# Transposing normalised inputs and attention output by DMA in place of TensorE, in a graph-attention layer

## The chip, the cores and the metric

The kernel runs on one core of a Trainium2 chip. The metric is device time in microseconds: the median of three runs, and beside it one profiled execution, of which the trace shows a span from the first to the last instruction. Engines are named as in the profile: PE is TensorE, PEld its weight loads, DVE VectorE, ACT ScalarE, POOL GpSimd, SP SyncE, and a q behind a name is the engine's instruction queue.

## The reference

`x` is 64 graphs of 128 nodes with 256 features, `adj` 64 adjacency matrices of 128 x 128, all float32. There are eight heads of 32.

```python
normed = _layernorm(hidden, g1, b1)
q = (normed @ Wq + bq).reshape(B, N, H, Hd).transpose(0, 2, 1, 3)     # k, v alike
logits = jnp.einsum('bhnd,bhmd->bhnm', q, k) / math.sqrt(Hd)
logits = logits + (2.0 * adj - 1.0)
weights = jax.nn.softmax(logits, axis=-1)
weights = weights * (0.25 + 0.75 * adj)
weights = weights / jnp.maximum(weights.sum(axis=-1, keepdims=True), 1e-06)
attended = jnp.einsum('bhnm,bhmd->bhnd', weights, v)
hidden = hidden + attended.transpose(0, 2, 1, 3).reshape(B, N, D) @ Wo + bo
h2 = _layernorm(hidden, g2, b2)
ff = jax.nn.gelu(h2 @ Wf1 + bf1, approximate=False) @ Wf2 + bf2
return hidden + ff
```

## The kernel before

A unit is four graphs (U = 4, 512 nodes), and there are 16 units. The nodes of a graph lie on the 128 partitions; all 64 graphs stay in SBUF (`hid`). Every float32 operand of a product is split into two float16 halves, `hi` by a copy with a cast and `lo` by a subtraction, and each product is three products of halves (hi x hi, hi x lo, lo x hi).

A unit goes through these steps. Statistics (`stats`, `aggregate` on VectorE) and `inv_std` on GpSimd give mean and scale; `normalise` on ScalarE writes `nrm[k]`, where k is 0 for the first norm and 1 for the second. `norm_transposes` (line 591) turns `nrm[k]` on TensorE: two pieces of four float32 transposes each, into one PSUM bank per piece. `norm_hi` on ScalarE (L368) and `norm_lo` on VectorE (L937) read the bank and write the halves `nT[k]`, features on partitions. `qk_piece` (four, six matmuls of 512 columns each) and `val_piece` (two, twelve of 256) project, `qk_hi_part`, `qk_lo_part` and others split again. `rough_logits`, `maximum`, `shift_transposes`, `rows_of_shift` and `logits` give the shifted logits for two graphs at a time; `add_adjacency`, `exp_of` and `weighted` the weights; `p_hi_part` and `p_lo_part` (GpSimd) their halves; `mix_values` (four, one per graph) the products with the values; `denominator`, `reciprocal` and `attended` the attention output `att`. `att_transposes` (L664) turns two graphs of `att` on TensorE, `att_hi` (ScalarE) and `att_lo` (VectorE) split it, and `project`, `residual` follow. After the second norm come eight `ff1_piece` (six matmuls of 512 columns), `gelu`, `h_hi_part` (ScalarE), `h_lo_part` (GpSimd), and eight quarters of `ff2_piece` (twelve matmuls of 256 columns), then `finish` (VectorE), which counts `out_ready`, and `store`.

Each engine runs an order that is written out by hand in its function `iteration(i)`: the steps of units i - 3 to i - 7 stand interleaved, so that in the steady part TensorE always has work of several units. `steady` runs the first eight iterations unrolled, then a hardware loop, then the rest unrolled. Waits are semaphore counts ahead of the instruction. PSUM is small: three banks `flex` go round between all these pieces, so that a piece often waits until another engine has emptied its bank. `nT[k]` has one buffer per norm. `table_of` reloads ScalarE's function table twice per unit, for exp and for GELU. `tick` is an addition on one column of VectorE that stands between dependent instructions. SP issues the loads of `x` and `adj` and the stores, in the order of its own `iteration`; ScalarE's queue only loads four weights at the start.

## Time and profile before

| | us |
|---|---|
| median of three runs (711.3 to 712.23) | 712.2 |
| the profiled execution | 711.93 |
| its span | 710.1 |
| TensorE busy | 676.6 |
| ScalarE, VectorE, GpSimd busy | 527.1, 516.9, 461.9 |

The profile has one page and several views of the trace. In the chain of waits each row is a stretch of the chain of work that ended last: what comes off such a row comes off the time, as far as nothing else takes its place. In a view by windows a row gives each engine's busy time in one stretch. In a view by groups a row gives instructions of one line and shape: the count, the busy time and mean duration, and the idle time of the engine ahead of them with what ended it. TensorE's instructions overlap, so that steps in the chain of waits, and not the durations of single matmuls, tell what one costs.

### The profile page before, as it was taken

The numbers are of one execution on the slowest core, as the hardware profiler recorded it, in microseconds if no ns is written. First come the engines' busy times: TensorE is split into PE (matmuls) and PEld (weight loads), VectorE is DVE, ScalarE is ACT, GpSimd is POOL, SyncE is SP. The second block draws the span as 40 slices with busy tenths as digits, with TensorE's granted clock in tenths as the row PEclk, the third lists the DMA queues.
The fourth block names the chain that finished last, engine by engine and source line by source line (L and its number), as shares of the span: only waits on it lengthen the run. The fifth ranks groups of instructions, "written<-read, shape, count | busy, mean of one in ns | idle before, by whom it ended". The sixth has DMA issues, their size and how long they took to land.

```text
span 710.1 us, 20514 instructions
## 1 busy us (share of the span) xinstructions
PE 676.6 (95%) x8596; PEld 486.2 (68%) x8596; DVE 516.9 (73%) x939; ACT 527.1 (74%) x845; POOL 461.9 (65%) x393
## 2 busy tenths in 40 slices
PE   4688799999999999999999999999999999999996
PEld 3366568686776868676776867677686767768665
DVE  4698977787777778777777878677787777778410
ACT  3576795978779597877959688786969778687662
POOL 2154797676758667675867767686876757476841
PEclk9988999999999999999999999999999999999999
DMA  8311010010101010010101001010000000000000
GB/s 228 115 38 47 1 47 31 26 36 17 47 30 44 30 41 18 15 44 30 44 30 44 15 16 47 31 47 31 17 20 15 29 17 17 31 2 32 1 30 31
DMA packets 31165, 25.41 MB, mean 36 GB/s; under 512 B 3840, under 2 KB 30848, under 8 KB 31104
## 3 DMA queue, kind: packets, MB, share of 16 engines
q1 hardware_dynamic: 30016, 23.48, 10.6%
q8 instruction: 47, 0.77, 0.4%
q10 hardware_dynamic: 1088, 1.05, 0.4%
q14 instruction: 14, 0.11, 0.1%
HBM read 16.13 MB, written 8.39 MB: 35 GB/s over the span
## 4 chain that ended last, share of the span: by engine, by line
PE 90%; DVE 5%; DMA 1%; ACT 1%; SPq 1%; issue 1%; POOL 0%; POOLq 0%; DVEq 0%
PE flex L564 46%; PE flex L690 23%; PE mixed L564 5%; PE flex L591 4%; PE logit L642 3%; PE flex L664 2%; PE mixed L657 2%; PE logit L634 2%; DVE shift L950 1%; DMA hid<-in_x 1%; PE logit L622 1%; PE flex L596 1%; DVE p L960 1%; DVE e L955 1%; PE mixed L552 0%
## 5 line engine op out<-in xcount | busy, mean ns | idle before, releaser
L286 POOL TENSOR_TENSOR p_lo<-p,p_hi 128x1024 f16<-128x1024 f32 x64 | 140.2, 2192 | 102.5 <-ACT p_hi L393 102.5
L289 POOL TENSOR_TENSOR h_lo<-h,h_hi 128x512 f16<-128x512 f32 x128 | 146.1, 1162 | 30.5 <-ACT h_hi L403 29.9
L690 PE MATMUL flex<-wf_hi,h_hi 128*128 128x256 f16 x512 | 139.7, 273 | 3.5 <-POOL h_lo L289 2.8
L690 PE MATMUL flex<-wf_hi,h_lo 128*128 128x256 f16 x512 | 139.6, 273 | 0.0
L690 PE MATMUL flex<-wf_lo,h_hi 128*128 128x256 f16 x512 | 139.5, 273 | 0.0
L955 DVE TENSOR_TENSOR e<-logit,adjT 128x1024 f32<-128x1024 f32 x64 | 76.6, 1219 | 41.6 <-PE logit L642 41.6
L564 PE MATMUL flex<-nT_hi,wf_hi 128*128 128x512 f16 x256 | 97.1, 379 | 0.0
L564 PE MATMUL flex<-nT_hi,wf_lo 128*128 128x512 f16 x256 | 97.0, 379 | 0.0
L564 PE MATMUL flex<-nT_lo,wf_hi 128*128 128x512 f16 x256 | 97.0, 379 | 0.0
L399 ACT ACTIVATE h<-flex,bias_folded 128x512 f32<-128x512 f32 x128 | 87.2, 681 | 7.6 <-PE flex L564 7.5
L950 DVE TENSOR_REDUCE shift<-logit 128x16 bf16<-128x2048 f32 x32 | 73.2, 2287 | 14.1 <-PE logit L622 14.0
L393 ACT ACTIVATE p_hi<-p 128x1024 f16<-128x1024 f32 x64 | 67.4, 1053 | 18.4 <-DVE p L960 18.4
L403 ACT ACTIVATE h_hi<-h 128x512 f16<-128x512 f32 x128 | 79.8, 623 | 1.3
L960 DVE TENSOR_TENSOR p<-e,weight 128x1024 f32<-128x1024 f32 x64 | 79.3, 1239 | 0.0
L363 ACT ACTIVATE nrm<-hid,offset,rstd 128x256 f32<-128x256 f32 (+1 forms) x128 | 67.6, 589 | 9.2 <-POOL offset L270 7.2
L390 ACT ACTIVATE e<-e 128x1024 f32<-128x1024 f32 x64 | 66.9, 1048 | 1.2 <-DVE e L955 1.2
L379 ACT ACTIVATE qT<-flex,bias_folded 128x512 f16<-128x512 f32 x32 | 21.9, 684 | 49.9 <-PE flex L564 49.9
L276 POOL TENSOR_TENSOR hid<-hid,bf_row 128x1024 f32<-128x1024 f32 (+1 forms) x16 | 39.3, 2454 | 30.0 <-ACT nrm L363 30.0
L368 ACT ACTIVATE nT_hi<-flex 128x512 f16<-128x512 f32 x64 | 34.7, 590 | 31.0 <-PE flex L591 31.0
L690 PEld LDWEIGHTS flex<-wf_hi,h_hi 128*128 128x128 f16 x512 | 50.1, 98 | 11.1 <-POOL h_lo L289 3.3
L276 POOL TENSOR_TENSOR hid<-hid,bo_row 128x1024 f32<-128x1024 f32 (+1 forms) x16 | 38.2, 2385 | 25.4 <-ACT nrm L363 25.4
L690 PEld LDWEIGHTS flex<-wf_hi,h_lo 128*128 128x128 f16 x512 | 50.1, 98 | 5.8
(123 smaller groups left out, 1711.7 us busy)
## 6 DMA issues: line engine op xcount, KB each, us to landing
hid<-in_x SPq DMA_DIRECT2D x16, 512.0 KB, 4.6
out<-hid SPq DMA_DIRECT2D x32, 256.0 KB, 2.2
adj_sb<-in_adj SPq DMA_DIRECT2D x16, 256.0 KB, 3.0
h_hi<-in_L_gnn_Wf SPq DMA_DIRECT2D x1, 1024.0 KB, 6.5
h_lo<-in_L_gnn_Wf SPq DMA_DIRECT2D x1, 1024.0 KB, 9.0
h<-in_L_gnn_Wq ACTq DMA_DIRECT2D x1, 256.0 KB, 4.4
h<-in_L_gnn_Wk ACTq DMA_DIRECT2D x1, 256.0 KB, 5.5
h<-in_L_gnn_Wv ACTq DMA_DIRECT2D x1, 256.0 KB, 5.9
```

Of the source, the lines that this page charges most:

```text
L276: pool.tensor_tensor(h, h, row[:, :].unsqueeze(1).to_broadcast([P, U, D]), ALU.add)\
L286: pool.tensor_tensor(p_lo[s][:, :], p32[s][:, :], p_hi[s][:, :], ALU.subtract).then_inc(p_lo_ready, 1)
L289: pool.tensor_tensor(h_lo[:, f, :], h32[:, f % 4, :], h_hi[:, f, :], ALU.subtract).then_inc(h_lo_pool, 1)
L363: ins = act.activation(nrm[k][:, j, :], hid[:, bass.ds(u * U + j, 1), :].rearrange("p a n -> p (a n)"), ACT.Identity, bias=offset[k][:, j: ...
L393: act.activation(p_hi[j % 2][:, :], p32[j % 2][:, :], ACT.Copy).then_inc(p_hi_ready, 1)
L399: act.activation(h32[:, f % 4, :], of[:, :], ACT.Gelu, bias=bias_folded[:, 4 + f:5 + f], scale=1.0 / WS).then_inc(gelu_done, 1)
L403: act.activation(h_hi[:, f, :], h32[:, f % 4, :], ACT.Copy).then_inc(h_hi_ready, 1)
L564: mm = pe.matmul(dst, lhs, rhs, start=(n == 0), stop=(n == len(pairs) - 1))
L690: mm = pe.matmul(dst[:, jj * D:(jj + 1) * D], lhs, rhs, start=(f == 0 and n == 0), stop=(f == FC - 1 and n == 2))
L950: dve.tensor_reduce(shift[:, :].rearrange("p (r x) -> p r x", x=HD)[:, :, 0:2 * DC], logit[:, :].rearrange("p (r s q) -> p r s q", r=HC, q ...
L955: dve.tensor_tensor(e32[j][:, :].rearrange("p (r c q) -> p r c q", r=HC, c=DC), logit_of(j % 2), adjT[:, j, :].unsqueeze(1).unsqueeze(1).t ...
L960: dve.tensor_tensor(p32[j % 2][:, :].rearrange("p (h q) -> p h q", q=P), e32[j][:, :].rearrange("p (h q) -> p h q", q=P), weight[:, j, :]. ...
```

## The change

The halves are now made before the transposition. `norm_hi` reads `nrm[k]` from SBUF and writes the high halves, two graphs at a time, to `n16[k][0]`; `norm_lo` subtracts and writes `n16[k][1]`. For the first norm GpSimd does the first two graphs and VectorE the others, for the second norm VectorE does both. `att_hi` and `att_lo` do the same from `att` to `a16`, pair 0 on GpSimd and pair 1 on VectorE; `a16` has one buffer for both pairs. DMAs with `transpose=True` on SP's queue then write `nT[k]` (`norm_T`: 128 x 1024 float16, four per unit) and `aT` (`att_T`: 128 x 512 float16, four per unit). `norm_transposes` and `att_transposes` are gone from TensorE. `nT[k]` is laid out graph by graph, so the moving operand of `qk_piece` and `ff1_piece` is four runs of 128 columns, 256 columns apart.

All engines' orders are written anew: `opening` and `closing` are lists of steps with constants, and between them a hardware loop runs `iteration(i)` for i from 9 to 15. The closing leaves out the last two reloads of the exp table. `tick` becomes a reciprocal and stands only in the loop. On VectorE `norm_lo` of the second norm's second half stands directly ahead of `finish` of a unit's second half; in the opening, statistics of the first units stand ahead of the low halves of the weights. In GpSimd's list `att_lo` follows the fourth `p_lo_part` of a unit, and `norm_lo(0, ...)` waits for the previous unit's `nT_ready`. ScalarE's `att_hi` of pair 1 waits for `aT_ready` of pair 0, ahead of `gelu` 4 to 7; VectorE's `att_lo` of pair 1 waits likewise, ahead of `add_adjacency`.

The core of the diff, with the loop bodies of SP and TensorE:

```diff
-        nT = [(sb(f"nT_hi{k}", [P, DC, T], F16), sb(f"nT_lo{k}", [P, DC, T], F16)) for k in range(2)]
+        n16 = [(sb(f"n_hi{k}", [P, U, D], F16), sb(f"n_lo{k}", [P, U, D], F16)) for k in range(2)]
+        nT = [(sb(f"nT_hi{k}", [P, U, DC, N], F16), sb(f"nT_lo{k}", [P, U, DC, N], F16)) for k in range(2)]
...
-        aT_hi, aT_lo = sb("aT_hi", [P, DC, 2 * N], F16), sb("aT_lo", [P, DC, 2 * N], F16)
+        a16 = sb("a_hi", [P, 2, D], F16), sb("a_lo", [P, 2, D], F16)
+        aT = [(sb(f"aT_hi{p}", [P, 2, DC, N], F16), sb(f"aT_lo{p}", [P, 2, DC, N], F16)) for p in range(2)]
...
+            def norm_T(k, u, part):
+                sp.dma_start(nT[k][part][:, :, :, :].rearrange("p j c t -> p (j c) t"),
+                             n16[k][part][:, :, :].rearrange("p j d -> p (j d)"), transpose=True)\
+                    .then_inc(nT_ready[k][part], 16)
+
+            def att_T(u, pr, part):
+                sp.dma_start(aT[pr][part][:, :, :, :].rearrange("p j c t -> p (j c) t"),
+                             a16[part][:, :, :].rearrange("p j d -> p (j d)"), transpose=True)\
+                    .then_inc(aT_ready[part], 16)
...
+                sp.wait_ge(out_ready, i * 2 - 12)
+                store(i - 7, 1)
+                norm_T(1, i - 6, 0)
+                norm_T(1, i - 6, 1)
+                sp.wait_ge(att_T_hi, i * 2 - 9)
+                sp.nop(nofuse=True)
+                att_T(i - 5, 0, 0)
+                sp.wait_ge(att_lo_pool, i - 4)
+                sp.nop(nofuse=True)
+                att_T(i - 5, 0, 1)
+                sp.wait_ge(adj_T, i - 3)
+                load_adj(i - 3)
+                sp.wait_ge(att_T_hi, i * 2 - 8)
+                sp.nop(nofuse=True)
+                att_T(i - 5, 1, 0)
+                sp.wait_ge(att_lo_ready, i - 4)
+                sp.nop(nofuse=True)
+                att_T(i - 5, 1, 1)
+                load_x(i)
+                sp.wait_ge(out_ready, i * 2 - 11)
+                store(i - 6, 0)
+                norm_T(0, i - 3, 0)
+                norm_T(0, i - 3, 1)
...
+                sp.wait_ge(out_ready, 30)
+                store(14, 1)
+                norm_T(1, 15, 0)
+                norm_T(1, 15, 1)
...
+            def norm_lo(k, u, half):
+                js = slice(2 * half, 2 * half + 2)
+                pool.tensor_tensor(n16[k][1][:, js, :], nrm[k][:, js, :], n16[k][0][:, js, :], ALU.subtract)\
+                    .then_inc(norm_lo_pool[k], 1)
+
+            def att_lo(u, pr):
+                pool.tensor_tensor(a16[1][:, :, :], att[:, 2 * pr:2 * pr + 2, :], a16[0][:, :, :], ALU.subtract)\
+                    .then_inc(att_lo_pool, 1)
...
-            def norm_hi(k, u, c, of):
-                act.activation(nT[k][0][:, c, :], of[:, :], ACT.Copy).then_inc(norm_T_hi[k], 1)
+            def norm_hi(k, u, half):
+                js = slice(2 * half, 2 * half + 2)
+                act.activation(n16[k][0][:, js, :], nrm[k][:, js, :], ACT.Copy).then_inc(norm_hi_ready[k], 1)
...
-            def att_hi(u, pr, of):
-                act.activation(aT_hi[:, :, :].rearrange("p c t -> p (c t)"), of[:, :], ACT.Copy).then_inc(att_T_hi, 1)
+            def att_hi(u, pr):
+                act.activation(a16[0][:, :, :], att[:, 2 * pr:2 * pr + 2, :], ACT.Copy).then_inc(att_T_hi, 1)
...
-            def norm_transposes(k, u, c, dst):
-                for j in range(U):
-                    mm = pe.transpose(dst[:, j * P:(j + 1) * P], nrm[k][:, j, c * P:(c + 1) * P], ident[:, :])
-                mm.then_inc(norm_T[k], 1)
...
-                accumulate(dst[:, :], products([(w_hi[:, c, cols], w_lo[:, c, cols], n_hi[:, c, :], n_lo[:, c, :])
+                accumulate(dst[:, :].rearrange("p (j t) -> p j t", t=N), products([(w_hi[:, c, cols], w_lo[:, c, cols], n_hi[:, :, c, :], n_lo[:, :, c, :])
...
-            def att_transposes(u, pr, dst):
-                for c in range(DC):
-                    for jj in range(2):
-                        mm = pe.transpose(dst[:, (c * 2 + jj) * P:(c * 2 + jj + 1) * P],
-                                          att[:, 2 * pr + jj, c * P:(c + 1) * P], ident[:, :])
-                mm.then_inc(att_T, 1)
...
+                pe.wait_ge(att_ready, i * 4 - 23)
+                pe.wait_ge(p_lo_ready, i * 4 - 22)
+                mix_values(i - 6, 1)
+                qk_piece(i - 5, 2, flex[1])
+                pe.wait_ge(qk_lo, i * 4 - 19)
+                qk_piece(i - 5, 3, flex[0])
+                pe.wait_ge(att_ready, i * 4 - 22)
+                pe.wait_ge(val_lo, i * 2 - 10)
+                mix_values(i - 6, 2)
+                pe.wait_ge(nT_ready[1][1], i * 16 - 96)
+                pe.wait_ge(nT_ready[1][0], i * 16 - 96)
+                ff1_piece(i - 7, 0, flex[2])
+                pe.wait_ge(qk_hi, i * 4 - 16)
+                rough_logits(i - 5, 0)
+                pe.wait_ge(qk_lo, i * 4 - 17)
+                ff1_piece(i - 7, 1, flex[1])
+                pe.wait_ge(gelu_done, i * 8 - 55)
+                ff1_piece(i - 7, 2, flex[2])
+                pe.wait_ge(gelu_done, i * 8 - 54)
+                ff1_piece(i - 7, 3, flex[1])
+                pe.wait_ge(gelu_done, i * 8 - 53)
+                val_piece(i - 5, 0, flex[2])
+                pe.wait_ge(gelu_done, i * 8 - 52)
+                pe.wait_ge(adj_loaded, i * 16 - 64)
+                adj_transposes(i - 5, flex[1])
+                pe.wait_ge(att_ready, i * 4 - 21)
+                pe.wait_ge(p_lo_ready, i * 4 - 20)
+                mix_values(i - 6, 3)
+                shift_transposes(i - 5, 0)
+                pe.wait_ge(qk_lo, i * 4 - 16)
+                ff1_piece(i - 7, 4, flex[0])
+                pe.wait_ge(shift_rows_ready, i * 2 - 9)
+                logits(i - 5, 0)
+                pe.wait_ge(weight_ready, i - 4)
+                ff1_piece(i - 7, 5, flex[1])
+                pe.wait_ge(val_sum, i * 2 - 9)
+                ff1_piece(i - 7, 6, flex[2])
+                pe.wait_ge(gelu_done, i * 8 - 51)
+                pe.wait_ge(aT_ready[1], i * 32 - 176)
+                project(i - 6, 0, flex[0])
+                pe.wait_ge(gelu_done, i * 8 - 50)
+                ff1_piece(i - 7, 7, flex[1])
+                pe.wait_ge(logit_moved, i * 4 - 18)
+                rough_logits(i - 5, 1)
+                pe.wait_ge(gelu_done, i * 8 - 49)
+                pe.wait_ge(aT_ready[0], i * 32 - 160)
+                pe.wait_ge(aT_ready[1], i * 32 - 160)
+                project(i - 6, 1, flex[2])
+                pe.wait_ge(resid_done, i * 2 - 11)
+                val_piece(i - 5, 1, flex[0])
+                pe.wait_ge(gelu_done, i * 8 - 48)
+                ff2_piece(i - 7, 0, 0, flex[1])
+                pe.wait_ge(shift_ready, i * 2 - 8)
+                shift_transposes(i - 5, 1)
+                pe.wait_ge(h_lo_pool, i * 8 - 48)
+                ff2_piece(i - 7, 0, 1, flex[1])
+                ff2_piece(i - 7, 0, 2, flex[1])
+                ff2_piece(i - 7, 0, 3, flex[1])
+                pe.wait_ge(shift_rows_ready, i * 2 - 8)
+                logits(i - 5, 1)
+                pe.wait_ge(resid_done, i * 2 - 10)
+                ff2_piece(i - 7, 1, 0, flex[2])
+                ff2_piece(i - 7, 1, 1, flex[2])
+                pe.wait_ge(p_lo_ready, i * 4 - 19)
+                mix_values(i - 5, 0)
+                ff2_piece(i - 7, 1, 2, flex[2])
+                ff2_piece(i - 7, 1, 3, flex[2])
+                pe.wait_ge(nT_ready[0][1], i * 16 - 48)
+                pe.wait_ge(nT_ready[0][0], i * 16 - 48)
+                qk_piece(i - 4, 0, flex[0])
+                pe.wait_ge(out_ready, i * 2 - 12)
+                qk_piece(i - 4, 1, flex[2])
...
-                dve.tensor_tensor(tick_out[:, :], quarter[:, :], quarter[:, :], ALU.add)
+                dve.reciprocal(tick_out[:, :], quarter[:, :])
...
-            def norm_lo(k, u, c, of):
-                dve.tensor_tensor(nT[k][1][:, c, :], of[:, :], nT[k][0][:, c, :], ALU.subtract)\
-                    .then_inc(norm_T_lo[k], 1)
+            def norm_lo(k, u, half):
+                js = slice(2 * half, 2 * half + 2)
+                dve.tensor_tensor(n16[k][1][:, js, :], nrm[k][:, js, :], n16[k][0][:, js, :], ALU.subtract)\
+                    .then_inc(norm_lo_ready[k], 1)
...
-            def att_lo(u, pr, of):
-                dve.tensor_tensor(aT_lo[:, :, :].rearrange("p c t -> p (c t)"), of[:, :],
-                                  aT_hi[:, :, :].rearrange("p c t -> p (c t)"), ALU.subtract).then_inc(att_T_lo, 1)
+            def att_lo(u, pr):
+                dve.tensor_tensor(a16[1][:, :, :], att[:, 2 * pr:2 * pr + 2, :], a16[0][:, :, :], ALU.subtract)\
+                    .then_inc(att_lo_ready, 1)
```

## Rows read from the trace of the kernel before

**Rows 1.** The page, part 1: busy us, share of span, instructions per engine.

```profile
PE 676.6 (95%) x8596; PEld 486.2 (68%) x8596; DVE 516.9 (73%) x939; ACT 527.1 (74%) x845; POOL 461.9 (65%) x393
```

**Rows 2.** Busy time by windows: stretch, length, engines, clock, DMA share, GB/s.

```profile
60.00:80.00 20.00, 15.13 (x269) 12.64 (x266) 17.43 (x34) 12.46 (x20) 9.93 (x9) 0.79 0.14 41
...
355.00:396.00 41.00, 40.95 (x535) 29.51 (x534) 31.43 (x58) 32.08 (x53) 28.55 (x24) 1.00 0.10 32
...
628.00:711.00 83.00, 74.78 (x804) 54.60 (x802) 34.62 (x68) 50.12 (x79) 45.07 (x39) 1.00 0.06 21
```

**Rows 3.** Chain of waits, whole span: start us, us, what.

```profile
19.68 4.98 PE flex L564 x12
...
80.53 6.65 PE flex L564 x36
...
613.32 6.51 PE flex L564 x36
```

**Rows 4.** Chain of waits from 355 to 397 us, parts of one period.

```profile
359.56 0.06 PE logit L627
...
362.27 0.34 PE logit L634 x16
362.61 0.67 PE logit L642 x48
363.28 1.02 PE flex L591 x8
364.30 2.62 PE flex L690 x24
366.92 0.59 PE mixed L564 x24
367.51 0.18 PE mixed L657 x8
...
380.83 0.44 PE flex L664 x4
...
382.05 1.32 PE flex L564 x6
...
389.56 0.59 PE flex L664 x4
```

**Rows 5.** Groups by form, ScalarE, VectorE and GpSimd.

```profile
L368 ACT ACTIVATE nT_hi<-flex 128x512 f16<-128x512 f32 x64 | 34.7, 590 | 31.0 <-PE flex L591 31.0
...
L403 ACT ACTIVATE h_hi<-h 128x512 f16<-128x512 f32 x128 | 79.8, 623 | 1.3
...
L937 DVE TENSOR_TENSOR nT_lo<-flex,nT_hi 128x512 f16<-128x512 f32 x64 | 42.0, 679 | 3.0 <-ACT nT_hi L368 3.0
...
L924 DVE TENSOR_TENSOR tick_out<-quarter 128x1 f32<-128x1 f32 x48 | 24.1, 502 | 1.6
...
L990 DVE SCALAR_TENSOR_TENSOR hid<-flex,hid 128x512 f32<-128x512 f32 x20 | 13.7, 687 | 28.0 <-PE flex L690 27.4
...
L289 POOL TENSOR_TENSOR h_lo<-h,h_hi 128x512 f16<-128x512 f32 x128 | 146.1, 1162 | 30.5 <-ACT h_hi L403 29.9
```

**Rows 6.** VectorE's instructions in time, 355 to 396.5 us: start, us, what.

```profile
355.06 0.16 DVE L924 TENSOR_TENSOR tick_out<-quarter 128x1 f32<-128x1 f32 x1
...
385.64 0.79 DVE L924 TENSOR_TENSOR tick_out<-quarter 128x1 f32<-128x1 f32 x1
```

**Rows 7.** The page, part 6: DMA issues, KB each, median us to landing.

```profile
hid<-in_x SPq DMA_DIRECT2D x16, 512.0 KB, 4.6
out<-hid SPq DMA_DIRECT2D x32, 256.0 KB, 2.2
adj_sb<-in_adj SPq DMA_DIRECT2D x16, 256.0 KB, 3.0
```

**Rows 8.** One line's instructions, the stores' issue on SP: duration ns min/median/max.

```profile
L204 SPq DMA_DIRECT2D out<-hid x32: 380/381/397, 115.2 to 707.6; - x32
```

**Rows 9.** Chain of waits from 628 to 711 us.

```profile
669.56 1.28 ACT L359
```

More of the change, by code:

```diff
@@ L147, in gnn_layer @@
         bias_added = [sem(f"bias_added{k}") for k in range(2)]
-        norm_T = [sem(f"norm_T{k}") for k in range(2)]
-        norm_T_hi = [sem(f"norm_T_hi{k}") for k in range(2)]
-        norm_T_lo = [sem(f"norm_T_lo{k}") for k in range(2)]
+        norm_hi_ready = [sem(f"norm_hi_ready{k}") for k in range(2)]
+        norm_lo_ready = [sem(f"norm_lo_ready{k}") for k in range(2)]
+        norm_lo_pool = [sem(f"norm_lo_pool{k}") for k in range(2)]
+        nT_ready = [[sem(f"nT_{part}_ready{k}") for part in ("hi", "lo")] for k in range(2)]
         adj_T, adjT_ready, weight_ready = sem("adj_T"), sem("adjT_ready"), sem("weight_ready")
@@ L165, in gnn_layer @@
         block = ctx.enter_context(nc.Block())
-        def past(engine, semaphore, value):
-            if not (isinstance(value, int) and value <= 0):
-                engine.wait_ge(semaphore, value)
-        def live(u):
-            return not isinstance(u, int) or 0 <= u < UNITS
-        def first(u):
-            return isinstance(u, int) and u == 0
-        def early(u):
-            return isinstance(u, int) and u < 3
-        def steady(engine, iteration):
-            for i in range(LEAD + 1):
-                iteration(i)
-            with engine.Fori(LEAD + 1, UNITS - 2) as i:
-                iteration(i)
-            for i in range(UNITS - 2, UNITS + LEAD):
-                iteration(i)
         @block.sync
@@ L231, in _ @@
             sp.dma_start(raw_f2, Wf2.rearrange("(c p) n -> p c n", p=P)).then_inc(w_loaded[5], 16)
-            def iteration(i):
-                if live(i - 7):
-                    sp.wait_ge(out_ready, i * 2 - 12)
-                    store(i - 7, 1)
-                if live(i - 3):
-                    past(sp, adj_T, i - 3)
-                    if not first(i - 3):
-                        load_adj(i - 3)
-                if live(i):
-                    past(sp, x_loaded, i * 16)
-                    if not early(i):
-                        load_x(i)
-                if live(i - 6):
-                    sp.wait_ge(out_ready, i * 2 - 11)
-                    store(i - 6, 0)
@@ L250, in _ @@
+            opening()
+            with sp.Fori(FROM, UPTO) as i:
+                iteration(i)
+            closing()
             sp.wait_ge(stored, 16 * (B // 2))
@@ L343, in _ @@
+            opening()
+            with pool.Fori(FROM, UPTO) as i:
+                iteration(i)
+            closing()
         @block.scalar
@@ L548, in _ @@
+            opening()
+            with act.Fori(FROM, UPTO) as i:
+                iteration(i)
+            closing()
         @block.tensor
@@ L876, in _ @@
+            opening()
+            with pe.Fori(FROM, UPTO) as i:
+                iteration(i)
+            closing()
         @block.vector
@@ L1140 @@
+            opening()
+            with dve.Fori(FROM, UPTO) as i:
+                iteration(i)
+            closing()
 _INS = ["x", "adj"] + ["L0_gnn_" + n for n in (
```

3460 lines of the change are left out of this document (2943 added, 517 removed).

## The prediction

> **What bounds the kernel now.** I read the page's busy times first: TensorE is busy for 95% of the span and no other engine passes 74% [rows 1]. A share over the whole span mixes stages, so the second view is busy time by stretches: from 355 to 396 us TensorE is busy for 40.95 of 41.00 us, with ScalarE at 32.1, VectorE at 31.4 and GpSimd at 28.6; from 60 to 80 us it is busy for 15.1 of 20 at a granted clock of 0.79, and over the last 83 us for 74.8 [rows 2]. Third, the chain that ended last: the projection of unit 2 starts at 80.53 and that of unit 15 at 613.32 [rows 3], so thirteen periods take 532.8 us, 41.0 each, and inside a period the chain is TensorE and nothing else [rows 4]. What leaves TensorE in the steady part therefore shortens the time one for one, as long as what replaces it arrives in time. Before 80 us and at the end it is the latency of a chain over several engines.
>
> **What the change takes from TensorE.** A period of the chain holds two sets of eight float32 transposes of normalised inputs at 1.02 us (helper `norm_transposes`, L591; one stands, the other is at 395.71) and two sets of four of the attention output at 0.44 and 0.59 us (`att_transposes`, L664) [rows 4]: 3.07 us. The new period is 41.0 - 3.07 = 37.9 us, and thirteen of them give 39.9 us. After 613 us the same sets stand in the chain twice (inputs) and four times (attention): 2 x 1.02 + 2 x 0.44 + 2 x 0.59 = 4.1 us.
>
> **What the other engines get.** ScalarE keeps its four plus two halvings per unit, from SBUF instead of PSUM: 623 ns (`h_hi`) against 590 (`nT_hi`) [rows 5], +0.2 us, so 32.3 of 37.9. VectorE gives one low half of the inputs and one of the attention output to GpSimd: -2 x 0.68 [rows 5]. GpSimd does them at 1.16 us (same form as `h_lo`) [rows 5]: 30.9 of 37.9. No engine's sum reaches the period. VectorE's low halves now read two SBUF operands. The row that speaks on this is the one-column `tick`, which reads SBUF twice: 0.16 us in one place and 0.79 in another [rows 6], 502 ns on average [rows 5], though its size never changes. So such an instruction can be held up by 0.6 us; by what, the rows don't say. `norm_lo` of the second norm stands directly ahead of `finish` on VectorE, and TensorE's second piece of the next projection waits for that `finish`: 0 to 0.6 us per unit, of which I take 0.3, as the average of the row lies in the middle: 13 x 0.3 = +3.9 us. The rows that fall away on VectorE, and the cheaper tick, are off the chain and cost or give nothing.
>
> **The moving operand** of the projection and of the first feed-forward layer becomes four runs of 128 columns. Below: nothing. Above: as if it were four matmuls of 128 columns at 0.06 us (L627 [rows 4]), 0.24 against 1.32 / 6 = 0.22 us, +0.02 for each of 72 per unit, 1.6 us per unit. I take nothing, as the number of columns is the same and 0.06 is the step of a lone matmul with a weight load of its own.
>
> **The DMAs are the open price.** No row shows a transposing DMA. A unit needs four of 256 KB (`norm_T`, both norms, both halves) and four of 128 KB, all on SP's queue, in the order that the diff writes out. Bounds per 256 KB: a store of that size lands 2.2 us after issue, the adjacency load, also 256 KB, 3.0, and 512 KB of x 4.6 [rows 7]; SP needs 0.38 us for an issue [rows 8]. The pair that matters stands behind a store. If the three overlap: 3 x 0.38 + 3.0 = 4.1 us (3.3 with 2.2); if each waits for the one before: 0.38 + 2T, so 6.4 with T = 3.0 and 9.6 with T = 4.6. I take 4.1: the adjacency load has the same size and nearly the same short runs.
>
> What covers the pairs: `norm_T(0)` starts behind `out_ready` and the first store of a unit, and the next projection waits for it. Between lie the logits (0.34 + 0.67), twice 24 matmuls of the second feed-forward layer (2.62 each) and one `mix_values` (0.59 + 0.18) [rows 4], 7.0 us, less `finish` at 0.69 [rows 5] and two steps of 0.05: **6.2 us of cover**. `norm_T(1)` starts behind the second store; TensorE does four projection pieces (1.32 each) and two `mix_values` (0.77) ahead of `ff1_piece`: 6.8 less 0.8, **6.0 us of cover**. With 4.1 both are hidden; beyond the cover every us is paid in every unit. `att_T` of the first pair follows the last `p_lo` and `att_lo` (1.16) on GpSimd, while TensorE does `mix_values` (0.77), three `ff1_piece` (1.32 each) and logits (1.0): 4.5 us of cover. For the second pair TensorE adds another `project`, `ff1_piece` and rough logits, 3.0 us, against about 2.1 us of `attended`, halving and low half: 5.8 us. Transfers of 128 KB by the rows above fit in both.
>
> The new waits, and who stands behind them. SP: whatever is late at `out_ready` delays both transposes and all of `att_T` behind them. ScalarE: `att_hi` of the second pair waits for the first pair's transpose (its buffer is single); behind it wait GELU 4 to 7, and TensorE's first feed-forward pieces on their banks. VectorE: `att_lo` waits likewise, behind it `add_adjacency`, which the second half's rough logits need. GpSimd: `norm_lo(0)` waits for the previous unit's transpose; behind it are the last `p_lo` and all `h_lo`. With transposes of 3 us all of these are old when reached; I take zero.
>
> One rule speaks against the change: the Trainium skill, "VectorE: DVE Perf Modes", The three transpose paths, gives 1309 ns for a 128x128 block through the DMA and 390 on TensorE; the trace has 1.02 / 8 = 0.13 us on TensorE [rows 4], so the 390 is not this kernel's. By those 1309 ns in series the 48 blocks of a unit would be an estimated 63 us, and the kernel far slower. The Trainium skill, "DMA: Bandwidth & Descriptors", Latency and other measured facts, gives 261 GB/s for transposes, by which 256 KB would be an estimated 1.0 us of transfer and hidden. No run here shows either.
>
> **Start and end.** At the start the first projection (19.68 us [rows 3]) now waits for two DMAs in place of two sets of cold transposes and two evacuations; statistics go ahead of the weights on VectorE, so I take zero. Below: VectorE, at 17.4 of 20 us before 80 us [rows 2], loses some 2 us in each of the first units, and with the earlier statistics that is up to -8. Above: two DMAs of 4.6 us in series in place of two steps of a microsecond, +8. At the end `norm_T(1, 15)` stands on SP behind `out_ready` 30 and a store, so TensorE runs dry after unit 14's last piece: 0.8 + 3 x 0.38 + 3.0 = 5.0 us (10.4 in series). The closing drops the two reloads of the exp table in units 14 and 15: 1.28 us [rows 9] each, ahead of the last `h_hi` that the second layer waits for: -2.6 us.
>
> **Sum.** The profiled execution took 711.9 us (span 710.1 and 1.8 around it; the median of the runs is 712.2). 711.9 - 39.9 - 4.1 + 3.9 + 5.0 - 2.6 = **674.2 us**.
>
> **Rivals.**
> (a) *Small waits that return.* The pair at 6.4 us leaves 0.2 + 0.4 us per unit, VectorE's low halves wait 0.6 instead of 0.3: 13 x (0.6 + 0.3) = 12 us, so 686; with a late start of 8 us 694. For it: the cover is only 1.5 times my value, and three engines in a period of 37.9 us stand at 79 to 85%. Against: in the period before TensorE did not idle with them at 70 to 78%.
> (b) *The strided operand costs.* 1.6 us x 13 + 3 = 24 us: 698. Against: columns and weight loads are as before.
> (c) *Slower: the transposes run in series and last.* The mechanism is the one queue: each transpose waits for the one before, at 4.6 us each the pair takes 9.6, TensorE stands 3.4 us ahead of the projection and 3.6 ahead of the feed-forward, in each unit. 13 x (7.0 - 3.07) = +51.1 us, and the end is at its 10.4: 711.9 + 51.1 - 4.1 + 10.4 - 2.6 = **767 us**. It decides at a sum of waits of 3.07, a pair of 7.6 us, that is 3.6 us per transpose in series. For it: nothing in the trace bounds a transpose, and the pairs stand late on the queue. Against: plain DMAs of that size land in 2.2 to 3.0 us. The 1309 ns of the Trainium skill's page would lead to this rival, further on.
>
> **Chances.** Forecast 0.52 (661 to 684), (a) 0.22, (b) 0.06, (c) 0.17, a tie of (a) and (c) within 0.2% of before 0.03. A measurement of this kernel tells about 0.2% from no change. Faster 0.80, same 0.03, slower 0.17. The range leaves out (c) and the tie: from 661 (start -8, no wait on VectorE, pair at 3.3) to 706 ((b) with a late start of 8).
>
> **What would show it.** Right: periods of 37.9 us, both transposing lines gone from TensorE, its busy share over 98% in the middle, transposes landing within 3 us of issue. Wrong: a wait of the first projection piece or of `ff1_piece` 0 on a DMA (a or c by size), L564 rows with 512 columns over 0.22 us apart (b), TensorE waiting for `finish` (VectorE's share of a).

## The result and the profile after

The changed kernel takes **699.6 us** (median of 4 runs, 698.7 to 702.3) where the kernel before takes 712.2: ratio 0.983, interval 0.980 to 0.986. The forecast was 674.2 in a range of 661 to 706. The sign is right and the time lies in the range, but of the 38 us forecast only 12.6 came. The profiled execution took 698.7 us, its span is 696.9.

To see where the rest went, the span is cut at two marks that both kernels have: `finish` of the first half of unit 0 and of unit 13 on VectorE. VectorE's instructions in time, first of the kernel before, then of the changed kernel (start, us, instruction):

```profile
114.46 0.68 DVE L990 SCALAR_TENSOR_TENSOR hid<-flex,hid 128x512 f32<-128x512 f32 x1
...
645.27 0.68 DVE L990 SCALAR_TENSOR_TENSOR hid<-flex,hid 128x512 f32<-128x512 f32 x1
```

```profile
122.94 0.69 DVE L2843 SCALAR_TENSOR_TENSOR hid<-flex,hid 128x512 f32<-128x512 f32 x1 [0.44 <-PE flex L1996]
...
621.58 0.69 DVE L2843 SCALAR_TENSOR_TENSOR hid<-flex,hid 128x512 f32<-128x512 f32 x1 [0.50 <-PE flex L1996]
```

| stretch | before | after | difference | forecast |
|---|---|---|---|---|
| start, to the first mark | 114.5 | 122.9 | +8.5 | 0 |
| thirteen periods | 530.8 (40.83 each) | 498.6 (38.36 each) | -32.2 | -36.0 |
| from the second mark to the end of the span | 64.8 | 75.3 | +10.5 | -1.7 |

The periods came nearly as forecast; 19 us were given back at the two ends. The forecast counted its thirteen periods from the projection of unit 2 to that of unit 15 (80 to 613 us), some 32 us ahead of these marks, so its zero at the start and its -1.7 at the end hold for these stretches to within about 2 us.

**The middle.** The page, part 1, of the changed kernel (answers to [rows 1]), and busy time by windows (stretch, length, engines, clock, DMA share, GB/s; answers to [rows 2]):

```profile
PE 640.2 (92%) x8212; PEld 444.3 (64%) x8212; DVE 518.5 (74%) x880; ACT 535.3 (77%) x837; POOL 530.1 (76%) x425
```

```profile
273.00:311.00 38.00, 38.00 (x512) 26.66 (x510) 31.83 (x56) 32.94 (x53) 32.86 (x27) 1.00 0.33 76
```

TensorE has 36 us less work, and over 38 us of the middle it is busy for every microsecond; a period there is now 38.1 long.

**The start.** Chain of waits, beginning of the span (start, us, what); the first projection was at 19.68 before [rows 3]:

```profile
17.52 3.78 SPq L183
...
21.46 4.35 DMA nT_lo<-n_lo
25.82 0.05 issue
25.86 7.59 PE flex L1883 x24
```

The first transposing DMA keeps SP for 3.78 us, the second lands 4.35 us after its issue. When they are issued, 2.5 MB of loads are still under way on the same queue: the feed-forward's two weight matrices of 1 MB each and x(3). Later in the opening the chain runs through GpSimd and another transpose, which it never did before:

```profile
66.91 1.12 POOL a_lo L521
...
68.10 4.38 DMA aT_lo<-a_lo
...
101.34 2.36 POOL hid L503
...
106.94 1.29 PE flex L1883 x6
```

**The end.** Chain of waits from 628 us:

```profile
628.73 0.70 DVE hid L2843
...
629.45 0.38 SPq L194
...
629.87 1.28 SPq L183
...
631.19 4.95 DMA nT_lo<-n_lo
...
636.19 7.90 PE flex L1883 x24
...
665.94 3.14 DMA nT_lo<-n_lo
...
669.21 4.18 PE flex L1883 x12
```

Twice the chain leaves TensorE for `finish`, store, two issues and a landing: 628.73 to 636.19 ahead of unit 14's feed-forward (7.5 us) and 663.45 to 669.21 ahead of unit 15's (5.8 us). In the second TensorE stands idle. In the first it still does two `mix_values` of unit 15, which wait for VectorE and GpSimd, and only the last 2.68 us go to the tile; its instructions in time, with the idle time ahead of each and what ended it:

```profile
629.81 0.19 PE L1883 MATMUL mixed<-v_hi,p_hi 128*128 128x33 f16 x1 [1.12 <-DVE att L2826]
...
632.48 0.19 PE L1883 MATMUL mixed<-v_hi,p_hi 128*128 128x33 f16 x1 [1.72 <-POOL v_lo L508]
...
636.19 0.61 PE L1883 MATMUL flex<-nT_hi,wf_hi 128*128 128x512 f16 x1 [2.68 <-DMA nT_lo<-n_lo]
```

What follows is slow as well: 24 matmuls of 512 columns take 7.90 us and 12 take 4.18, where six take 1.32 in the steady part [rows 4], so 5.3 and 2.6 would be due. The windows say why (the number after the five engines is the granted clock):

```profile
628.70:636.20 7.50, 2.00 (x65) 1.86 (x66) 4.37 (x9) 4.87 (x7) 7.08 (x4) 0.66 0.80 125
636.20:640.50 4.30, 4.30 (x11) 1.55 (x12) 0.00 (x0) 1.32 (x2) 2.72 (x3) 0.50 0.10 20
...
663.40:669.20 5.80, 0.01 (x1) 0.02 (x1) 0.69 (x1) 0.00 (x0) 0.00 (x0) 0.96 0.62 136
669.20:673.40 4.20, 4.19 (x13) 1.62 (x14) 0.00 (x0) 1.32 (x2) 0.01 (x1) 0.65 0.00 0
```

After a stretch with TensorE busy for 2.0 of 7.5 us the clock is at 0.50, which is the lower level, 1.2 GHz; after 5.8 us of standing it is 0.65, a mean of both levels. An uncovered wait thus costs the time that TensorE stands, and here 2.6 and 1.5 us behind it, 4.1 together.

### The profile page after: what moved, and what is told of

It reads as the page before. It is cut to its first block, busy times and chain, and to the rows that moved or that the text cites. A ratio compares the mean times of both kernels' runs of the same rounds, so it can differ in the third digit from the quotient of the medians.

```text
span 696.9 us, 19969 instructions
## 1 busy us (share of the span) xinstructions
PE 640.2 (92%) x8212; PEld 444.3 (64%) x8212; DVE 518.5 (74%) x880; ACT 535.3 (77%) x837; POOL 530.1 (76%) x425
## 4 chain that ended last, share of the span: by engine, by line
PE 43%; POOL 26%; issue 14%; DMA 6%; ACT 4%; DVE 3%; SPq 3%; POOLq 0%; DVEq 0%
PE flex L1883 23%; PE flex L1996 13%; POOL h_lo L525 7%; POOL p_lo L513 6%; DMA nT_lo<-n_lo 4%; POOL v_lo L508 3%; POOL rstd L494 2%; POOL hid L503 2%; PE mixed L1883 2%; POOL minus_mean L491 2%; POOL var_eps L492 2%; SPq L183 1%; DMA hid<-in_x 1%; PE logit L1956 1%; POOL n_lo L517 1%
## 5 line engine op out<-in xcount | busy, mean ns | idle before, releaser
L513 POOL TENSOR_TENSOR p_lo<-p,p_hi 128x1024 f16<-128x1024 f32 x64 | 142.0, 2219 | 63.9 <-ACT p_hi L950 63.9
L1883 PE MATMUL flex<-nT_hi,wf_hi 128*128 128x512 f16 x256 | 99.0, 387 | 10.2 <-DMA nT_lo<-n_lo 10.1
L1883 PE MATMUL flex<-nT_hi,wf_lo 128*128 128x512 f16 x256 | 98.5, 385 | 0.0
L1883 PE MATMUL flex<-nT_lo,wf_hi 128*128 128x512 f16 x256 | 98.5, 385 | 0.0
L2813 DVE TENSOR_TENSOR p<-e,weight 128x1024 f32<-128x1024 f32 x64 | 86.4, 1370 | 4.0 <-ACT e L947 4.0
L919 ACT ACTIVATE nrm<-hid,offset,rstd 128x256 f32<-128x256 f32 (+1 forms) x128 | 69.1, 588 | 19.3 <-POOL offset L497 15.4
L1883 PE MATMUL mixed<-v_hi,p_hi 128*128 128x33 f16 x512 | 45.6, 178 | 14.9 <-POOL p_lo L513 9.8
L2790 DVE TENSOR_TENSOR n_lo<-nrm,n_hi 128x512 f16<-128x512 f32 x48 | 53.3, 1110 | 4.2 <-ACT n_hi L925 3.4
L2780 DVE BATCH_NORM_STATS2 bn<-hid 128x6 f32<-128x256 f32 (+1 forms) x128 | 47.6, 413 | 11.8 <-DMA hid<-in_x 11.2
L1883 PEld LDWEIGHTS mixed<-v_hi,p_hi 128*128 128x128 f16 x512 | 41.4, 96 | 20.4 <-POOL p_lo L513 8.3
```

Source lines behind the costliest of these rows:

```text
L513: pool.tensor_tensor(p_lo[s][:, :], p32[s][:, :], p_hi[s][:, :], ALU.subtract).then_inc(p_lo_ready, 1)
L919: ins = act.activation(nrm[k][:, j, :], hid[:, bass.ds(u * U + j, 1), :].rearrange("p a n -> p (a n)"), ACT.Identity, bias=offset[k][:, j: ...
L1883: mm = pe.matmul(dst, lhs, rhs, start=(n == 0), stop=(n == len(pairs) - 1))
L2813: dve.tensor_tensor(p32[j % 2][:, :].rearrange("p (h q) -> p h q", q=P), e32[j][:, :].rearrange("p (h q) -> p h q", q=P), weight[:, j, :]. ...
```

## The experiments

All start from the changed kernel; `both_ends`, the sum of two of them, is the start of three more. Marks are those of the profiled execution; from one execution to another of the same opening the first mark moves by about 2 us (122.9, 120.6 in `tail_early`).

| kernel | median us | ratio to before (interval) | first mark | a period | second mark to end |
|---|---|---|---|---|---|
| before | 712.2 | 1 | 114.5 | 40.83 | 64.8 |
| changed | 699.6 | 0.983 (0.980 to 0.986) | 122.9 | 38.36 | 75.3 |
| tail_early | 690.0 | 0.969 (0.967 to 0.971) | 120.6 | 38.35 | 66.6 |
| all_early | 686.7 | 0.964 (0.962 to 0.966) | 122.4 | 38.19 | 65.6 |
| start_first | 693.2 | 0.973 (0.971 to 0.975) | 117.7 | 38.37 | 75.1 |
| both_ends | 680.2 | 0.955 (0.953 to 0.957) | 117.5 | 38.21 | 66.0 |
| gpsimd_light | 696.1 | 0.978 (0.976 to 0.980) | 119.5 | 38.43 | 75.4 |
| light_opening | 678.3 | 0.952 (0.950 to 0.954) | 113.9 | 38.17 | 66.8 |
| gpsimd_first | 684.3 | 0.961 (0.959 to 0.963) | 118.1 | 38.17 | 66.8 |
| plain_copies | 689.4 | 0.968 (0.966 to 0.970) | 120.2 | 38.20 | 70.3 |
| both_plain | 676.6 | 0.951 (0.949 to 0.953) | 113.4 | 38.17 | 65.3 |
| tensor_dummies | 735.2 | 1.033 (1.031 to 1.035) | 123.9 | 40.91 | 77.6 |
| ff2_two_products | 687.2 | 0.965 (0.962 to 0.967) | 121.4 | 37.89 | 71.3 |
| two_products_light | 684.5 | 0.962 (0.960 to 0.963) | 118.7 | 37.80 | 70.3 |

### The end: tail_early

```diff
+                sp.wait_ge(ff1_done, 112)
+                sp.nop(nofuse=True)
+                sp.wait_ge(norm_hi_ready[1], 30)
+                sp.nop(nofuse=True)
+                norm_T(1, 14, 0)
+                sp.wait_ge(norm_lo_ready[1], 30)
+                sp.nop(nofuse=True)
+                norm_T(1, 14, 1)
                 sp.wait_ge(out_ready, 27)
                 store(13, 0)
                 sp.wait_ge(out_ready, 28)
                 store(13, 1)
-                norm_T(1, 14, 0)
-                norm_T(1, 14, 1)
...
+                pe.wait_ge(out_ready, 28)
                 ff1_piece(14, 0, flex[2])
```

Unit 15 likewise.

> Only SP's order at the end is changed: the norm transposes of units 14 and 15 are issued on their own waits, ahead of the two stores. Theory (the end is lost because these two pairs stand behind finish and store with nothing left to cover them): in the changed kernel the low half of unit 14 ends at 628.6 and its tile lands at 636.2, that of unit 15 ends at 662.3 and lands at 669.2. With 1.3 us of issue and 3.1 us of landing right behind the low half they land at about 633.0 and 666.7, so 3.1 + 2.5 = 5.6 us less than the changed kernel's 699.6, that is 694 us (693 to 696). Rival (the low halves or the landing set this, not the place in the queue): 0 to 2 us, 698 to 700. By the prediction's own step, in which only unit 15 is uncovered: 2.5 us, 697.

690.0 us: 9.6 less than the changed kernel, more than expected; the stretch after the second mark falls by 8.7. Its chain of waits:

```profile
626.77 2.13 POOL p_lo L525
...
631.06 6.89 PE flex L1895 x24
...
656.54 3.30 DMA nT_lo<-n_lo
...
659.93 1.47 PE flex L1895 x6
```

Unit 14's tile is no longer what comes last (a `p_lo` on GpSimd is), and unit 15's chain now leads through the low half itself. Counted from the second mark, unit 14's feed-forward starts at 11.8 us instead of 14.6, nearly as expected (3.1 us earlier), and the wait ahead of unit 15's is some 3 us shorter. Most of the surplus of 3.1 us over the 5.6 is the clock: unit 14's 24 matmuls take 6.89 us instead of 7.90, and unit 15's first six take 1.47, where 12 took 4.18. The theory holds, and the prediction's view that only unit 15 is uncovered falls.

### Every period: all_early

```diff
                 load_x(i)
+                sp.wait_ge(val, i * 2 - 6)
+                sp.nop(nofuse=True)
+                sp.wait_ge(norm_hi_ready[0], i * 2 - 4)
+                sp.nop(nofuse=True)
+                norm_T(0, i - 3, 0)
+                sp.wait_ge(norm_lo_pool[0], i - 2)
+                sp.nop(nofuse=True)
+                sp.wait_ge(norm_lo_ready[0], i - 2)
+                sp.nop(nofuse=True)
+                norm_T(0, i - 3, 1)
                 sp.wait_ge(out_ready, i * 2 - 11)
                 store(i - 6, 0)
-                norm_T(0, i - 3, 0)
-                norm_T(0, i - 3, 1)
...
+                pe.wait_ge(val_sum, i * 2 - 8)
                 qk_piece(i - 4, 0, flex[0])
```

`norm_T(1, i - 6)` moves ahead of its store in the same way, and both do so in the straight code around the loop.

> As tail_early, and in every period both pairs of norm transposes are issued on their own waits ahead of the store they stood behind. Theory (the waits of TensorE for the low tile of about 4.4 us near 477, 516 and 593 us of the changed kernel come from that place in the queue, and the other periods hide the pair): the early periods stay at 38.1 to 38.2 us, the late ones come down to the same, 3 x 3 to 4 us, and with the end 5.6: 683 to 689 us. Rival (those waits are what other lateness, of GpSimd or VectorE, looks like, which falls on the next wait when one is removed): only the end's share, 692 to 696 us. If the transposes are hidden in no period: 13 x 4 us, 645 us.

686.7 us, inside the expectation. The periods in the loop were 38.1 and stay so: there the pair was hidden, as the prediction had it. The late ones, 38.3 to 39.1 us, come down to mostly 38.1; over the thirteen that is 13 x 0.17 = 2.2 us. A stretch among them by windows, in the changed kernel (first) and here (second):

```profile
463.00:502.00 39.00, 38.73 (x517) 27.34 (x515) 32.21 (x57) 33.71 (x54) 33.14 (x27) 1.00 0.33 62
```

```profile
463.00:502.00 39.00, 39.00 (x520) 27.61 (x519) 32.64 (x54) 33.34 (x53) 33.96 (x28) 1.00 0.30 67
```

### The start: start_first, then both together: both_ends

```diff
-            sp.wait_ge(x_loaded, 32)
-            load_x(2)
-            sp.dma_start(raw_f1, Wf1.rearrange("(c p) n -> p c n", p=P)).then_inc(w_loaded[4], 16)
-            sp.dma_start(raw_f2, Wf2.rearrange("(c p) n -> p c n", p=P)).then_inc(w_loaded[5], 16)
...
+                norm_T(0, 0, 1)
                 sp.wait_ge(x_loaded, 32)
+                load_x(2)
+                sp.dma_start(raw_f1, Wf1.rearrange("(c p) n -> p c n", p=P)).then_inc(w_loaded[4], 16)
                 sp.wait_ge(x_loaded, 48)
                 load_x(3)
...
+                sp.dma_start(raw_f2, Wf2.rearrange("(c p) n -> p c n", p=P)).then_inc(w_loaded[5], 16)
```

VectorE's and GpSimd's `norm_lo` of unit 0 also move ahead of the statistics that wait for x(2), and on VectorE the folding of the biases and the first `qk_lo_part` move ahead of those of x(2) and x(3).

> The loads of x(2), x(3), Wf1 and Wf2 are issued behind the first pair of transposes, and the low halves of unit 0 are made ahead of what waits for x(2). Theory (the start is lost because the first pair stands behind 2.5 MB of loads, which took it from 17.52 to 25.8 us, where its low half could be ready at about 16.5): first projection at about 21 instead of 25.86, and the 4.8 us carry through: 694.8 us (693 to 697). Rival 1 (3.78 us of issue and 4.35 us to landing belong to the first transposes as such): first projection at about 23, 697 us. Rival 2 (the weights of the feed-forward that now come later, and GpSimd's chain in the opening, take the gain back before the first second product of the feed-forward, at 118.97 in the changed kernel): 699 to 701 us.

693.2 us, 6.5 less. Chain of waits:

```profile
16.21 3.12 DMA nT_lo<-n_lo
...
19.37 4.88 PE flex L1883 x11
```

The projection starts at 19.4, where it was before the change, 6.5 us earlier, and the first mark moves by 5.2 us. The first transposes as such are not the cause: ahead of the loads the first keeps SP for 1.34 us instead of 3.78, and the low half lands 3.12 us after its issue instead of 4.35. The rest of the 6.5 us is the pair's earlier issue, on SP's queue and, for its operands, in VectorE's and GpSimd's order; this run moved all three together, so their shares are not shown.

> all_early and start_first in one kernel. Theory (the two losses are apart in time and add up: first finish 5.2 us earlier as in start_first, periods of 38.2 us and the end of 62 us as in all_early): 686.6 - 5.3 = 681.3 us (680 to 683). Rival (GpSimd, which stands on the chain of all_early for 39% of its span, takes back what the start gives): 684 to 687 us.

680.2 us: the two gains add up. This version is 4.5% faster than the kernel before and 2.8% faster than the changed one. Against the kernel before, 3.0 us remain at the start and 1.2 at the end.

### What remains of the start: gpsimd_light, light_opening, gpsimd_first

```diff
-                pool.tensor_tensor(n16[k][1][:, js, :], nrm[k][:, js, :], n16[k][0][:, js, :], ALU.subtract)\
+                pool.tensor_tensor(n16[k][1][:, js, 0:2], nrm[k][:, js, 0:2], n16[k][0][:, js, 0:2], ALU.subtract)\
```

and `att_lo` likewise, in `gpsimd_light`; in `light_opening` the same on top of `both_ends`, in the opening alone.

> GpSimd's share of the new low halves (half of the norm ahead of the attention, one pair of the attention output) is cut to two columns a row, so 2.4 us per unit less on GpSimd and nothing on the other engines; the rest of those low halves stays zero. Theory (TensorE sets the period; GpSimd, full from 97 to 120 us, lengthens the opening only, and VectorE beside it): early periods 38.1 us as before, the opening 2 to 4 us shorter, 693 to 697 us. Rival 1 (GpSimd's load is what makes the late periods long as well): 688 to 692 us. Rival 2 (GpSimd sets every period): 13 x 2.4 us, below 670 us. If it costs nothing anywhere: 699 to 700 us.

> both_ends with GpSimd's share of the new low halves cut to two columns a row in the opening only (units 0 to 5 of the norm, 0 to 3 of the attention; those low halves are zero in the rest). Theory (these subtractions, about 1.2 us each on GpSimd and on its chain four times ahead of the first second product of the feed-forward, are what is left of the start): first finish 3 to 4 us earlier than the 117.5 us of both_ends, 676 to 677.5 us. Rival (the landing of the transposes, 4.2 and 4.7 us on that chain, and not GpSimd's work): under 1 us, 679.5 to 680.5 us.

`gpsimd_light` takes 696.1 us, 3.5 less, all of it ahead of the first mark; the periods don't get shorter (38.43), so GpSimd's amount of work doesn't set them. `light_opening` puts the first mark at 113.9 instead of 117.5, as the theory said; the median, 678.3, is only 1.9 us below `both_ends` and a little above the expectation.

`gpsimd_first` also starts from `both_ends`; it keeps all the work and changes its order. For unit 0 (for unit 1 the bias moves behind as well, and VectorE's and SP's waits follow):

```diff
-                inv_std(0, 3)
-                pool.wait_ge(nT_ready[0][1], 32)
-                norm_lo(0, 2, 0)
                 pool.wait_ge(p_hi_ready, 4)
                 p_lo_part(0, 3)
                 att_lo(0, 0)
+                inv_std(0, 3)
+                pool.wait_ge(nT_ready[0][1], 32)
+                norm_lo(0, 2, 0)
```

> both_ends with another order on GpSimd in the opening: for units 0 and 1 the low half of the fourth weighted graph and the attention's low half come ahead of the statistics, the norm's low half and the bias of later units. Theory (what is left of the start, first finish 117.5 against 114.5 us in the kernel before, is GpSimd's queue ahead of these two steps: 4.3 us of it ahead of the fourth low half of unit 0, 4.6 us ahead of that of unit 1 in both_ends): first finish 3 to 6 us earlier, 674 to 677 us. Rival (the steps moved behind, whose transposes feed the next unit, then come late by as much): 679 to 681 us.

684.3 us, 4 more than `both_ends`, and the first mark at 118.1 instead of 117.5: the theory fell. Its chain of waits:

```profile
97.45 2.31 POOL hid L618
99.77 4.91 POOL h_lo L640 x4
104.67 2.31 POOL hid L618
106.98 5.45 POOL h_lo L640 x4
...
112.48 5.58 PE flex L2114 x36
```

The `norm_lo` and the bias that were moved behind still stand ahead of the `h_lo` that the second layer waits for last. From 97.45 to 112.43 us GpSimd's work follows without a gap: another order changes what is late, less work changes when. The two profiled executions differ by 0.9 us only, so where the 4 us of the medians arise isn't shown.

### What transposing costs beside copying: plain_copies, both_plain

```diff
-                sp.dma_start(nT[k][part][:, :, :, :].rearrange("p j c t -> p (j c) t"),
-                             n16[k][part][:, :, :].rearrange("p j d -> p (j d)"), transpose=True)\
+                sp.dma_start(nT[k][part][:, :, :, :].rearrange("p j c t -> p (j c t)"),
+                             n16[k][part][:, :, :].rearrange("p j d -> p (j d)"))\
```

> The transposing DMAs become plain copies of the same bytes between the same tiles, so what the products read is not transposed. Theory (a transposing DMA costs more issue and landing than a plain one, and the steady part hides both): issue 0.4 instead of 1.3 us, landing about 2.2 instead of 3.1 us, periods unchanged at 38.1 to 38.4 us, and start and the two uncovered pairs at the end gain 2.7 us each and the late periods some: 688 to 692 us. Rival (SP's queue or the 16 engines' load of the transposes sets the period): 1 us or more less in each of 13 periods, under 680 us. Rival (their cost is in the place in the queue alone): 697 to 700 us.

> both_ends with plain copies of the same bytes for the transposing DMAs (what the products read is not transposed). Theory (put in their best place, the transposes still cost their longer landing where they stand on the chain: three times in the opening and once at the end, about 1.5 us each, and 0.1 us a period): 680.2 - 6 - 1 = 673 us (671 to 676). Rival (placed early they cost nothing that a copy would not): 679 to 681 us.

`plain_copies` takes 689.4 us, as expected, 10.2 less than the changed kernel. `both_plain` takes 676.6 us, just above the expectation and only 3.6 less than `both_ends`. The issuing line, in `both_plain` and in the changed kernel (duration ns min/median/max):

```profile
L183 SPq DMA_DIRECT2D nT_hi<-n_hi x32: 464/465/537, 14.5 to 644.2; - x32
...
DMA to landing us min/median/max: 2.2/2.3/4.4
```

```profile
L183 SPq DMA_TRANSPOSE nT_hi<-n_hi x32: 1232/1288/3776, 17.5 to 664.6; - x32
...
DMA to landing us min/median/max: 3.1/3.2/7.4
```

A transpose of 256 KB costs 0.8 us more of issue than a copy, and lands a median of 3.2 us after its issue began where the copy takes 2.3. So nearly the whole difference is the issue: from its end on both take 1.8 to 1.9 us. Of the 10.2 us that copying saves in the changed kernel 3.6 are left once the transposes stand early; the other 6.6 go with their place in the queue. The first mark of `both_plain`, 113.4, is as low as that of `light_opening`, 113.9: in the opening GpSimd's subtractions and the landings stand on one chain, and taking either away brings the start of the kernel before. Rows of that chain in `both_ends`:

```profile
56.73 1.11 POOL n_lo L626
...
60.37 1.12 POOL a_lo L630
...
61.55 4.17 DMA aT_lo<-a_lo
...
91.22 1.82 POOL n_lo L626
```

Both at once weren't tried.

### What sets the period: tensor_dummies, ff2_two_products, two_products_light

```diff
+            def dummies(dst, n):
+                for j in range(n):
+                    pe.transpose(dst[:, j % U * P:(j % U + 1) * P], ident[:, :], ident[:, :])
...
             def project(u, pr, dst):
+                dummies(dst, 4)
```

with 8 each in `qk_piece(u, 0)` and `ff1_piece(u, 0)`.

> The changed kernel with 24 transposes of the identity per unit put back on TensorE, each into a bank that the next product overwrites: 8 ahead of the first projection, 8 ahead of the first piece of the feed-forward, 4 ahead of each output projection; nothing waits for them. Theory (TensorE's own work sets the period, so that the 3.07 us of transposes taken off it are what a period gained): 38.36 + 3.07 = 41.4 us a period, 13 x 3.07 = 40 us and up to 5 at the ends, 738 to 746 us. Rival (TensorE has slack behind GpSimd or the DMAs): 1.5 us a period or less, under 720 us.

735.2 us, a little under the expectation: periods of 40.91, +2.55. TensorE's transposes alone bring back the period of before (40.83).

```diff
-                    for n, (lhs, rhs) in enumerate(products(
-                            [(h_hi[:, f, tok], h_lo[:, f, tok], wf2_hi[:, f, :], wf2_lo[:, f, :])])):
+                    for n, (lhs, rhs) in enumerate(((h_hi[:, f, tok], wf2_hi[:, f, :]), (h_lo[:, f, tok], wf2_hi[:, f, :]))):
```

> The second product of the feed-forward leaves out its part h_hi by wf2_lo: 32 matmuls of 256 columns less per unit, 3.5 us of TensorE. Theory (TensorE is the only bound and the next engine is some way off): periods 34.6 us, 699.6 - 13 x 3.5 - 3 = 651 us (648 to 656). Rival (GpSimd, busy 34.9 of 40 us, with ScalarE ahead of it is right behind): periods of 36.5 to 37.5 us, 675 to 688 us. In between the next bound is read from the chain.

> ff2_two_products (the second product of the feed-forward without h_hi by wf2_lo) and gpsimd_light (GpSimd's share of the new low halves cut to two columns) together. Theory (the ring of waits that held ff2_two_products at 37.7 us a period runs through GpSimd's queue, where 2.4 us a unit are taken out): 35.3 to 36.5 us a period, 687.2 - 3.5 - 13 x 1.8 = 660 us (652 to 668). Rival (the ring's length is set by waits between ScalarE, VectorE and TensorE, not by GpSimd's work): 37.5 us a period, 681 to 685 us.

In the first the rival's time came, 687.2 us, though with periods of 37.89, longer than its 36.5 to 37.5: 3.5 us less on TensorE shorten one by 0.5. Its cause didn't: with GpSimd's 2.4 us taken out as well the period stays at 37.80, nearly as the rival of the second run had it, and the 2.7 us by which that run is faster are about what its first mark moves. Windows of the two:

```profile
273.00:311.00 38.00, 35.61 (x482) 23.67 (x481) 31.95 (x56) 33.23 (x53) 32.84 (x27) 1.00 0.33 76
```

```profile
273.00:311.00 38.00, 35.63 (x496) 23.69 (x493) 31.36 (x58) 33.23 (x54) 30.51 (x27) 1.00 0.34 77
```

TensorE idles for 2.4 us in each and no engine is full. Who waited for whom in `ff2_two_products`, 200 to 500 us (total us, times, longest):

```profile
PE mixed L1883 <- POOL p_lo L513: 9.3, 8, 1.2
...
DVE n_lo L2789 <- ACT n_hi L925: 8.7, 8, 1.1
...
PE flex L1883 <- DVE hid L2842: 7.4, 8, 1.0
```

Once in each period TensorE waits 1.2 us for `p_lo` and 1.0 for `finish`. Ahead of `finish` VectorE has both `norm_lo` of the second norm, and before the first of them it waits 1.1 us for ScalarE's `n_hi`. That is the place where the prediction put its 0.3 us; in the changed kernel TensorE hardly waits there in these periods. So the next limit, 37.7 us a period in the loop, stands right under TensorE's 38.1. That it is a ring of waits through several engines is an inference; how it closes is open, and GpSimd's amount of work isn't it.

## Why the prediction was half right

Two terms of the sum failed, the start at zero and the end at -1.7; the thirteen periods came. That the time lies in the range at all is luck: its upper end, 706, rested on rival (b), which isn't what happened.

- **TensorE's share: right.** 13 x 3.07 was taken off; a period of the loop went from 41.0 to 38.1 (forecast 37.9, and 38.2 with the wait below), TensorE is full, and `tensor_dummies` turns it round. The removed transposes are worth 2.6 to 2.9 us, somewhat less than the 3.07 read from the chain. That the sum for the periods fits so well is partly luck, as the 0.3 us of waits that it added were not paid.
- **Covers of 6.2 and 6.0 us: right in the loop.** The pair behind a store takes about 4.8 us there (0.38 + 1.29 + 3.1, where 4.1 was taken), and `all_early` gains nothing in those periods. In the straight code of the later ones it left 2.2 us in all, 0.17 a period over the thirteen. Rival (c), transposes in series, falls: landings overlap the next issue. The Trainium skill, "VectorE: DVE Perf Modes", The three transpose paths, gives 1309 ns for a block of 128 x 128, an estimated 10.5 us for the 8 blocks in series; the trace has 3.2 us for all 8, so the measurement decides.
- **VectorE's waits, 13 x 0.3: not paid.** Its low halves did get dearer, by 0.43 us on average, but beside TensorE's work, which is without a gap in the middle. GpSimd, at 32.9 us of 38.0, does more than the 30.9 forecast. Groups by form of the changed kernel, against 679 ns from PSUM and 1162 for the same form on GpSimd [rows 5]:

```profile
L2790 DVE TENSOR_TENSOR n_lo<-nrm,n_hi 128x512 f16<-128x512 f32 x48 | 53.3, 1110 | 4.2 <-ACT n_hi L925 3.4
...
L517 POOL TENSOR_TENSOR n_lo<-nrm,n_hi 128x512 f16<-128x512 f32 x16 | 20.6, 1286 | 2.8 <-DMA nT_lo<-n_lo 2.8
```

- **The strided operand, rival (b): falls.** Six matmuls of 512 columns take 1.29 us (at 106.94 in the chain above) where they took 1.32 [rows 4].
- **Start, taken as zero: failed, +8.5.** The step read only the chain's first pair as "two DMAs" and put its price at a bound of +8; it didn't follow the queue that they are issued on, where 2.5 MB of loads stand ahead (5.2 us at the first mark, `start_first`), nor the rest of the opening, whose chain runs through GpSimd's new subtractions and another landing. There 3.5 us at the first mark go with the subtractions (`light_opening`) and 4.1 with the transposes' longer issue (`both_plain`), each alone, so they belong to the chain of both. As the mark itself moves by about 2 us between executions, these shares are rough.
- **End, -1.7: failed, +10.5, by 12.2.** The sum had unit 15's pair at 5.0 us (it took 5.8) and left out unit 14's: its cover, four projection pieces of a unit 16, doesn't exist. The prediction worked the cover out for a period and never asked in which units the covering work is there. TensorE does 2.0 us of work in those 7.5, so 5.5 stand open, of which 2.68 wait for the tile and the others for VectorE and GpSimd. The slower clock behind the two waits, 2.6 + 1.5 us, was in no term. Of the 12.2 us these are 5.5 + 0.8 + 4.1 = 10.4. Another 1.3 lie in the marks: of the 4.1 us of transposes that the sum took off behind 613 us, the chain of the kernel before has 3.8 there and 2.8 behind its second mark. The last 0.5 stay open. `tail_early` gives 8.7 us back by the place in the queue alone.
- **A cover that doesn't add up.** The 5.8 us for the second attention pair don't come out of the terms given, 4.5 + 3.0 - 2.1 = 5.4; nothing hangs on it.
- **Rival (a)** named small waits in all periods, 686 us, or 694 with a late start. The time lies above both, and of its mechanism only the late start came, 8.5 us where it had 8.

## What to carry to other kernels

Work moved from a full engine to DMAs pays in the steady part if each landing is covered, but the cover has to be looked for unit by unit: the first units have loads ahead on the same queue, the last have no next unit's work. Issue such a transfer on its own operands' waits and not behind a store that happens to imply them, which alone was worth 13 us of 700 here (`all_early`). Before more is taken off the full engine, take off a known piece as a probe: the next limit stood 0.4 us below.

## What the runs showed of the hardware

- A transposing DMA of 256 KB keeps SP for 1.23 us at least and for 3.78 with 2.5 MB of loads under way ahead of it, a copy between the same tiles for 0.46. The Trainium skill, "DMA: Bandwidth & Descriptors", Latency and other measured facts, gives 261 GB/s for transposes with a non-contiguous middle dimension, an estimated 1.0 us of transfer for 256 KB. A landing at 3.2 us, of which 1.3 are issue, leaves room for it; no run here parts the transfer from the rest.
- Behind the two uncovered waits at the end the granted clock was 0.50 and 0.65, where in the kernel before it stayed at 1.00 over the last 83 us [rows 2]; 4.1 us of the miss are this.
- A subtraction of two SBUF operands took VectorE 1.11 us on average where the one from PSUM took 0.68, but half of them took 0.69 or less and the longest 2.39 (duration ns min/median/max):

```profile
L2790 DVE TENSOR_TENSOR n_lo<-nrm,n_hi x48: 633/694/2390, 17.7 to 659.9; 128x512 f16<-128x512 f32 x48
```

So the form by itself costs next to nothing, and some of its instructions are held up. With GpSimd's own low halves cut (`gpsimd_light`) the average falls to 0.99 only. On GpSimd one step of four columns, `var_eps`, took 0.16 us at 61.12 and 1.15 at 82.08 in the changed kernel's chain:

```profile
61.12 0.16 POOL var_eps L492
...
82.08 1.15 POOL var_eps L492
```

Who holds either up wasn't isolated.
